# Pair weights made between attention items, keys turned back by TensorE, probability transposes alternating with attending products

### Which function is being tuned?

```python
def _L0_xattn_ref(x, latents, ...):
    x = layer_norm(x, ln_m_g, ln_m_b)              # context tokens
    lat = layer_norm(latents, ln_l_g, ln_l_b)      # already normalised once
    q = lat @ Wq
    kv = jnp.concatenate([x, lat], axis=1) @ Wkv   # 768 keys
    k, v = jnp.split(kv, 2, axis=-1)               # 16 heads each
    dots = jnp.einsum('bhid,bhjd->bhij', q, k) * dim_head ** -0.5
    attn = jax.nn.softmax(dots, axis=-1)
    out = jnp.einsum('bhij,bhjd->bhid', attn, v)
    return out.transpose(0, 2, 1, 3).reshape(b, m, heads * dim_head) @ Wout

x = x + _L0_xattn_ref(ctx, _layernorm(x), ...)
x = x + _L0_ffn_ref(_layernorm(x), ...)            # 8 experts, top 2, linear
x = x + _L1_xattn_ref(_layernorm(x), ctx, ...)     # one head, gated
x = x + _L1_ffn_ref(_layernorm(x), ...)            # 8 experts, top 2, gelu
```

### What was edited?

The weights of pair 0 and the keys of batch 0 alone are made ahead of the first item. The first eight items take two heads of each batch in turn, so that the keys of batches 1 to 3 are made among the items; the weights of pairs 1 to 7 are made among the items as well, in bank 7. The keys are normalised on ScalarE, transposed, scaled and shifted per partition in the copy from PSUM, and TensorE transposes them back for the attending products (`keys_back`, through `PT_PS`). The six transposes of a half and the nine attending products that followed them are now issued alternating. Loads are split and reordered, buffers shared, and loops written out. The core of the diff:

```diff
+        keys_items, keys_back_items = {2: 2, 4: 3}, {0: 0, 3: 2, 5: 3}
+        WT_PS = bank(7, 0, 3 * P).rearrange("p (a n) -> p a n", a=3)
+        AB_PS = bank(7).rearrange("p (h a n) -> p h a n", h=2, a=2)
...
@@ tensor
+            def keys_back(b):
+                pe.wait_ge(keysT_copied, 2 * b + 2)
+                if b:
+                    pe.wait_ge(probsT_low_ready, 2 if b == 1 else 4 * b - 3)
+                for i in range(KT):
+                    last = transpose(PT_PS[:, i * P:(i + 1) * P], early[:, b * NK + i * P:b * NK + (i + 1) * P])
+                last.then_inc(kv_made, 1)
...
-            def probs_T(n, j, first):
+            def probs_T_waits(n, j):
                 pe.wait_ge(probs_ready, n * 2 + (j + 1))
-                if not first:
+                if n or j:
                     pe.wait_ge(probsT_low_ready, n * 2 + j)
...
+            def probs_T_tile(j, i):
+                return transpose(PT_PS[:, i * P:(i + 1) * P], probs[:, j, i * P:(i + 1) * P])
...
+            def attend_term(n, i, k):
+                b, (ph, pl) = batch_of(n), (probs_slot(n, w) for w in range(2))
+                keys, p = ((kvh, ph), (kvh, pl), (kvl, ph))[k]
+                return mm(Y_PS, keys[:, b, i, :], p[:, i, :], start=i == 0 and k == 0,
+                          stop=i == KT - 1 and k == 2, skip_group_check=True)
...
+            def probs_T_and_attend(n, j, m, half):
+                probs_T_waits(n, j)
+                attend_waits(m, half)
+                for i in range(3):
+                    probs_T_tile(j, 2 * i)
+                    attend_term(m, 3 * half + i, 0)
+                    turned = probs_T_tile(j, 2 * i + 1)
+                    if i == 2:
+                        turned.then_inc(probsT_made, 1)
+                    attend_term(m, 3 * half + i, 1)
+                    last = attend_term(m, 3 * half + i, 2)
+                if half:
+                    last.then_inc(attended_made, 1)
...
+            keys_T(0, 0)
+            pair_T(0)
+            keys_T(0, 1)
+            pair_AB(0, 0)
+            pair_AB(0, 1)
+            queries(0)
+            for n in range(ITEMS):
+                scores(n, 0)
+                if n in keys_items:
+                    keys_T(keys_items[n], 0)
+                    keys_T(keys_items[n], 1)
+                if n in keys_back_items:
+                    keys_back(keys_back_items[n])
+                if n == 1:
+                    probs_T(0, 1)
+                if n >= 2:
+                    probs_T_and_attend(n - 1, 1, n - 2, 1)
+                if n + 1 < ITEMS:
+                    queries(n + 1)
+                scores(n, 1)
+                if n in pairs_T:
+                    pair_T(pairs_T[n])
+                if n in pairs_AB:
+                    pair_AB(pairs_AB[n], 0)
+                    pair_AB(pairs_AB[n], 1)
...
+                if n:
+                    probs_T_and_attend(n, 0, n - 1, 0)
+                else:
+                    probs_T(0, 0)
+                if n >= 2:
+                    project(n - 2)
```

More of the change, by code:

```diff
@@ L53, in transformer_program @@
         ctx_sb = sb("ctx_sb", [P, B, CT, D])
[L54 to L58, removed]
+        ln_cols = sb("ln_cols", [P, 4])
+        early = sb("early", [P, B * KT * D])
+        kvf = early[:, :].rearrange("p (b i d) -> p b i d", b=B, i=KT)
+        kv = sb("kv", [P, 2, B, 2, NK], F16)
+        kvh, kvl = (kv[:, 0, :, i, :].rearrange("p b (i d) -> p b i d", i=KT) for i in range(2))
+        kth, ktl = (kv[:, 1, :, i, :] for i in range(2))
         w0 = sb("w0", [P, 4 * HEADS * DH])
@@ L141, in transformer_program @@
         PT_PS = ps[:, 4:6, :].rearrange("p a n -> p (a n)")
[L144 removed]
+        WT_PS = bank(7, 0, 3 * P).rearrange("p (a n) -> p a n", a=3)
+        AB_PS = bank(7).rearrange("p (h a n) -> p h a n", h=2, a=2)
+        KEYS_PS = (bank(5, 0, SQ), bank(4))
         Y_PS = bank(6, 0, SQ)
@@ L229, in hidden_bank, with head_of, batch_of, item_before @@
             return (7, 3, 6, 2)[f] if g is None else (2, 3, 6)[(g * FT + f) % 3]
[L231 to L236, removed]
+        def head_of(n):
+            return n % 2 if n < PAIR_ITEMS else n // B
+        def batch_of(n):
+            return n // 2 if n < PAIR_ITEMS else n % B
+        def item_before(n):
+            return max((m for m in range(n) if batch_of(m) == batch_of(n)), default=None)
+        def pair_T_item(p):
+            return 2 if p == 1 else PAIR_ITEMS * (p - 1) + 1
+        def pair_AB_item(p):
+            return 6 if p == 1 else PAIR_ITEMS * (p - 1) + 4
+        pairs_T = {pair_T_item(p): p for p in range(1, NPAIR)}
+        pairs_AB = {pair_AB_item(p): p for p in range(1, NPAIR)}
+        keys_items, keys_back_items = {2: 2, 4: 3}, {0: 0, 3: 2, 5: 3}
+        def probs_slot(n, w):
+            return ptT[:, n % PT_SLOTS, w * KT * SQ:(w + 1) * KT * SQ].rearrange("p (i q) -> p i q", i=KT)
+        def keys_tiles(part):
+            return part.rearrange("p (i d) -> p i d", i=KT)
         block = ctx.enter_context(nc.Block())
@@ L264, in _ @@
+            for e in range(E):
+                half_in(e, 0)
+                half_in(e, 1)
+            for e in range(E):
+                half_out(e, 0)
+                half_out(e, 1)
             for e in range(2):
@@ L269, in _ @@
                 load(sp, b2d[t * E:(t + 1) * E, t, :], A["L1_ffn_b2"], b2_loaded)
[L271 to L275, removed]
+            for e in range(2, E):
+                sp.wait_ge(expert_wT_made, 2 * e - 2)
+                load(sp, w1n[:, e % 2, :, :], w1_v[:, e, :, :], w1_loaded[e % 2])
+                load(sp, w2n[:, e % 2, :], w2_v[:, e, :], w2_loaded[e % 2])
             for c in range(2, 4):
@@ L325, in _ @@
[L325 to L339, removed]
@@ L427, in _ @@
-            weights_T(0)
-            for p in range(NPAIR):
-                if p + 1 < NPAIR:
-                    weights_T(p + 1)
-                else:
-                    queries_high(0, 0)
-                act.wait_ge(pair_ab_made, p + 1)
-                nc.scalar.copy(ab_all[:, 2 * p:2 * p + 2, 0::2, :], AB_PS[p % 2]).then_inc(pair_ab_high_ready, 1)
-                if p % 2:
-                    keys_T_high(p // 2, 0)
-                    keys_T_high(p // 2, 1)
-                if p % 2 and p + 1 < NPAIR:
-                    kv_high(p // 2)
@@ new lines, in keys_T, with normalise_keys @@
+            def keys_T(b, k):
+                lo, hi = KEY_PARTS[k]
+                act.wait_ge(keysT_made, 2 * b + k + 1)
+                g = 2 - 2 * k
+                nc.scalar.activation(early[:, b * NK + lo:b * NK + hi], KEYS_PS[k], ACT.Identity,
+                                     bias=ln_cols[:, g + 1:g + 2], scale=ln_cols[:, g:g + 1]).then_inc(keysT_copied, 1)
+            def normalise_keys(b, k, count):
+                act.wait_ge(key_shift_ready, count)
+                for i in (range(CT, KT), range(CT))[k]:
+                    m = b * KT + i
+                    src = ctx_sb[:, b, i, :] if i < CT else x_cur[:, QT * b + i - CT, :]
+                    nc.scalar.activation(kvf[:, b, i, :], src, ACT.Identity, bias=shift[:, m:m + 1],
+                                         scale=rstd[:, m:m + 1]).then_inc(keys_normalised, 1)
@@ L453, in attended_high @@
-            def attended_high(n, k):
-                act.wait_ge(attended_made, n + 1)
-                nc.scalar.copy(yh[:, k % 2, :], Y_PS).then_inc(attended_high_ready, 1)
-            def item(n, k, start=3, last=False):
-                if start >= 1:
-                    probs_T_high(n - 1, k - 1, 1)
-                exponentials(n, k, 0, start == 0)
-                if start == 0:
-                    kv_high(B - 1)
-                if start >= 2:
-                    attended_high(n - 2, k)
-                if not last:
-                    queries_high(n + 1, k + 1)
-                probs_T_high(n, k, 0)
-                exponentials(n, k, 1, start == 0)
@@ L473, in _, with probs_T_high @@
-            for k in range(8):
-                item(k, k, start=min(k, 3))
-            with act.Fori(1, ITEMS // 8 - 1) as p:
-                for k in range(8):
-                    item(p * 8 + k, k)
-            for k in range(8):
-                item(ITEMS - 8 + k, k, last=k == 7)
+                                     accum_out=den[:, 2 * (n % 8) + j, :]).then_inc(probs_ready, 1)
+            def probs_T_high(n, j):
+                act.wait_ge(probsT_made, n * 2 + (j + 1))
+                nc.scalar.copy(probs_slot(n, 0)[:, :, j * P:(j + 1) * P],
+                               PT_PS[:, 0:NK].rearrange("p (i q) -> p i q", i=KT)).then_inc(probsT_high_ready, 1)
@@ new lines, in _ @@
+            keys_T(0, 1)
+            pair_AB(0)
+            for k in range(2):
+                normalise_keys(1, k, 3)
+            queries_high(0)
+            for k in range(2):
+                normalise_keys(2, k, 4)
+            for n in range(ITEMS):
+                if n in keys_items:
```

(283 more changed lines are left out.)

431 lines of the change are left out of this document (153 added, 278 removed).

### What does the profiler show before the change?

How to read it: one execution, slowest core, us unless ns; L and a number is a source line. 1 busy time by engine, 2 the same in 40 slices (tenths; PEclk the granted TensorE clock), 3 DMA queues, 4 the chain that set the end, 5 groups by cost and what they waited for, 6 DMA issues and landing times.

```text
span 614.0 us, 13787 instructions
## 1 busy us (share of the span) xinstructions
PE 569.4 (93%) x4917; PEld 455.9 (74%) x4917; DVE 515.4 (84%) x1191; ACT 362.9 (59%) x728; POOL 60.1 (10%) x88
## 2 busy tenths in 40 slices
PE   4567999999999999999999999999998979999994
PEld 3455888888888888888888888888855758577773
DVE  2976888888888888888888888886597877999998
ACT  1436676666766667666676666765465464356542
POOL 1682000000000000000000000000053020000002
PEclk8669999999999999999999999999989998999998
DMA  8434000000000000000000000000000010112001
GB/s 221 140 105 167 2 2 1 1 2 0 0 0 0 0 0 0 0 0 0 0 0 0 0 1 1 1 1 2 2 1 1 1 62 9 35 36 69 0 2 35
DMA packets 15539, 13.83 MB, mean 23 GB/s; under 512 B 928, under 2 KB 12048, under 8 KB 15504
## 3 DMA queue, kind: packets, MB, share of 16 engines
q1 hardware_dynamic: 11248, 11.27, 5.9%
q10 hardware_dynamic: 4256, 2.10, 1.5%
HBM read 12.84 MB, written 0.52 MB: 22 GB/s over the span
## 4 chain that ended last, share of the span: by engine, by line
PE 80%; DVE 14%; ACT 2%; DMA 2%; issue 2%; ACTq 1%; POOL 1%; DVEq 0%
PE ps L1209 20%; PE ps L1134 16%; PE ps L1231 7%; PE ps L1233 7%; PE ps L1232 7%; PE ps L1491 2%; PE ps L1493 2%; PE ps L1492 2%; PE ps L1476 2%; PE ps L1478 2%; PE ps L1477 2%; DMA ctx_sb<-in_ctx 2%; DVE kvf L721 1%; PE ps L1295 1%; PE ps L1246 1%
## 5 line engine op out<-in xcount | busy, mean ns | idle before, releaser
L443 ACT CAST pth<-ps 128x768 f16<-128x768 f32 x128 | 102.3, 799 | 120.6 <-PE ps L1134 120.6
L788 DVE TENSOR_TENSOR ptl<-ps,pth 128x768 f16<-128x768 f32 x128 | 122.5, 957 | 27.1 <-ACT pth L443 26.3
L782 DVE TENSOR_REDUCE neg_max<-ps 128x1 f32<-128x768 f32 x128 | 121.3, 948 | 0.8 <-PE ps L1209 0.2
L450 ACT ACTIVATE probs<-ps,neg_max 128x768 f32<-128x768 f32 x128 | 115.7, 904 | 3.7 <-DVE neg_max L782 2.7
L1134 PE MATMUL ps<-ident,probs 128*128 128x128 f32 x812 | 111.1, 273 | 4.1 <-ACT probs L450 2.7
L1134 PEld LDWEIGHTS ps<-ident,probs 128*128 128x128 f32 x812 | 92.6, 141 | 20.6 <-ACT probs L450 3.9
L1209 PE MATMUL ps<-kv,qkh 128*128 128x512 f16 (+1 forms) x512 | 104.7, 327 | 0.9 <-ACT qkh L425 0.6
L1233 PE MATMUL ps<-pth,kv 128*128 128x256 f16 x384 | 104.7, 273 | 0.0
L1232 PE MATMUL ps<-ptl,kv 128*128 128x256 f16 x384 | 104.7, 273 | 0.0
L1231 PE MATMUL ps<-pth,kv 128*128 128x256 f16 x384 | 104.6, 273 | 0.0
L1209 PE MATMUL ps<-kv,qkl 128*128 128x512 f16 (+1 forms) x256 | 62.9, 327 | 0.0
(11 more groups left out here) (190 smaller groups left out, 989.0 us busy)
## 6 DMA issues: line engine op xcount, KB each, us to landing
w<-in_L_ffn_w_out SPq DMA_DIRECT2D x1, 2048.0 KB, 9.8
w1n<-in_L_ffn_w SPq DMA_DIRECT2D x8, 256.0 KB, 3.4
w2n<-in_L_ffn_w SPq DMA_DIRECT2D x8, 256.0 KB, 3.6
ctx_sb<-in_ctx ACTq DMA_DIRECT2D x4, 256.0 KB, 9.7
w<-in_L_xattn_Wkv SPq DMA_DIRECT2D x1, 768.0 KB, 10.9
x_cur<-in_x ACTq DMA_DIRECT2D x1, 512.0 KB, 4.6
w<-in_L_xattn_Wq SPq DMA_DIRECT2D x1, 384.0 KB, 9.2
w<-in_L_xattn_Wout SPq DMA_DIRECT2D x1, 384.0 KB, 10.5
```

Source lines behind the costliest of these rows:

```text
L443: nc.scalar.copy(pth[:, k % 2, :, j * P:(j + 1) * P], PT_PS[:, 0:NK].rearrange("p (i q) -> p i q", i=KT)).then_inc(probsT_high_ready, 1)
L450: nc.scalar.activation(probs[:, j, :], S_PS[j][:, 0:NK], ACT.Exp, bias=neg_max[:, j:j + 1], accum_out=den[:, 2 * (k % 8) + j, :]).then_inc ...
L782: nc.vector.tensor_reduce(neg_max[:, j:j + 1], S_PS[j][:, 0:NK], op=ALU.max, axis=AX.X, negate=True).then_inc(max_ready, 1)
L788: nc.vector.tensor_tensor(ptl[:, k % 2, :, q], PT_PS[:, 0:NK].rearrange("p (i q) -> p i q", i=KT), pth[:, k % 2, :, q], ALU.subtract).then ...
```

### How long did it take before?

| | us |
|---|---|
| median of three runs | 615.3 (614.93 to 615.59) |
| span of the profiled execution | 614.0 |
| TensorE (PE) busy | 569.4 (93%) |
| VectorE (DVE) busy | 515.4 (84%) |
| ScalarE (ACT) busy | 362.9 (59%) |
| GpSimd (POOL) busy | 60.1 (10%) |
| TensorE share of the chain that ended last | 80% |

### Faster or slower?

The edit cost 20.8% of the run time.

The changed kernel takes 743.2 us (743.06 to 744.02, three runs) against 615.3: the ratio is 1.208, 95% interval 1.206 to 1.210. It is 128 us slower. The profiled execution took 743.06 us with a span of 741.2.

A forecast was written before the change was run, and what follows sets the result against it. TensorE was taken to set the pace before, the ring through one PSUM buffer after. 615.3 + 75 (ring) - 20 (start) + 8 (weights and keys) = 678, a few pieces hidden, so 675.0 us, range 632 to 692.

The forecast's parts named there:

- a longer ring through the transposes' one PSUM buffer: Head attention: transposes, ScalarE copy, VectorE subtraction grow from 2.78 to 3.54 us per half and set the pace, +75 us.
- an earlier start: Before the first item: with only one pair and one batch made ahead, first scores come sooner, some 20 us less.
- weights and keys between the items: Among the items: seven pairs' weights and the keys return there, adding some 8 us.
- a few of these hidden: Between items: some weight and key pieces fall inside TensorE's new waits, taking the sum from 678 to 675.0 us.
- TensorE's instructions keep their pace: TensorE in head attention: alternating keeps its work the same, transposes and products already following each other at 0.109 us.
- the copy starts later: ScalarE's copy of turned tiles: seven attending products ahead of the sixth transpose delay it by 0.76 us.
- the waits are the same: Transposes and attending products: alternating leaves the waits unchanged, with the ring taking 0.60 us more per half, +75 us.
- the rest of the change: Outside the alternation: 20 us less at the start against 8 us more between items, 12 us of gain.
- The way it could have ended faster: Head attention: copies keep up behind the later transposes, so only the start counts, about 602 us; chance of faster 0.13.

### Why the direction was right and the size was not

**The main cause.** The forecast was 675 us, range 632 to 692: 75 us more for a longer ring through the transposes' one PSUM buffer, 20 us less for an earlier start, 8 us more for weights and keys between the items, and a few of these hidden. It took 743.2. Putting the transposes and the attending products in alternating order is 113 to 118 of the 128 us: undoing it alone in the changed kernel gave 630.4 us instead of 743.2, and doing it alone in the kernel before gave 734.1 instead of 616.3. An item takes 4.20 + 3.59 = 7.79 us in place of 5.89, in 62 items 118 us.

**Right: TensorE's instructions keep their pace, but the copy starts later.** The prediction said that alternating saves nothing, since f32 transposes and f16 products already followed each other at 0.109 us, and that seven products ahead of the sixth transpose delay ScalarE's copy by 0.76 us. The trace after shows the same 0.109 us spacing, and the sixth transpose 1.34 us after the first in place of 0.55.

**Right: the one PSUM buffer's ring takes over.** Six transposes, ScalarE's copy and VectorE's subtraction must be done before the next six transposes may write. This ring was predicted at 3.54 us per half in place of 2.94; it measures 3.59 us in the change and 3.55 us with the alternation kept in every second half only (682.6 us against 630.4 without it, of which some 8 us are dips of TensorE's clock). At 0.65 us in each of 124 halves it is 81 us, where 75 were forecast.

**Wrong: "the waits are the same", so that the ring would be the whole price, 75 us.** Each instruction's waits did stay the same; what the prediction missed is where they stand. TensorE starts its instructions in the order of the program, and alternating needs the products' inputs before the second instruction. So the products' wait for their own PSUM (VectorE's subtraction of the item before the last) moved ahead of all six transposes in every second half. Kept alone, with nothing alternating, that wait makes this half 3.42 us in place of 2.95 and the kernel 23.6 us slower (654.0 against 630.4). Together with the late transpose it adds up, 3.42 + 0.76 = 4.18 against 4.20 us measured, because the subtraction itself follows the late transpose through ScalarE's queue: the trace shows the copy of the tiles at 312.25, the exponentials at 312.94, the copy of the attended products at 313.83, its subtraction at 314.24 and the next transposes at 314.80. Against two halves at the ring's 3.59 us it is (4.20 - 3.59) x 62 = 38 us more; 81 + 38 = 119, where the alternation alone in the kernel before cost 117.8.

**Wrong in size and sign: the rest of the change, forecast at 12 us of gain, loses 14.** Without the alternation the kernel took 630.4 us beside 616.3. The early start is there and more: 26 us at the first scores (16.32 instead of 42.49) where 20 were forecast. But by item 8 the lead is 5.6 us, since the first eight items now carry the keys and the first weights, and by the last scores it has become a lag of 14.5. The 8 us for weights and keys between items were forecast without a working. The weights of seven pairs cost 25.4 us by leaving them out, 3.6 a pair; with them left out the first eight items, which then carry the keys alone, still took 65.5 us in place of 50.0. TensorE waits 0.64 us for the queries' low half before each piece may write the shared bank, and the serial steps of a piece stand between the scores and the next transposes. In part they were hidden in TensorE's new waits, as forecast: over items 8 to 60, which hold six pairs' weights, the changed kernel took 421.7 us, 16.6 more than 52 items of 7.79, where with the alternation undone the pieces cost 20.4 (326.5 against 306.2). That is most of the difference between 113 and 118 us.

**The way it could have ended faster,** the ring not binding and only the start counting (602 us), needed both costs to be absent: with the alternation undone and the weights of seven pairs left out the kernel takes 605.0 us.

### What carries over to other kernels?

Before two streams of one in-order engine are interleaved, write down for each of them which wait stood ahead of it alone: afterwards every wait stands ahead of both. If the streams already follow each other without a gap there is nothing to win, and the one whose result others wait for belongs first. When a ring through a single buffer hides by only 0.16 us, any delay of the last instruction before its reader shows, less those 0.16 us, once for each turn. Work moved out of a start into a full pipeline costs its waits on shared banks as well as its own time.

### What did the runs show of the hardware that was not expected?

TensorE's granted clock dipped from 1.00 to 0.50, 1.2 GHz, in items 8 to 60: five times in the kernel that alternates in every second half only (mean 0.98 from 96 to 400 us), twice in the changed kernel (from 136 to 140 and from 200 to 206 us), and not at all in the kernel with the alternation undone (mean 1.00). By the lengths of the items it fell in, a dip cost 1.6 to 1.7 us in the first of these kernels, 1.0 and 1.4 in the changed one. In the first of these kernels one followed a stretch of 2 us in which TensorE was busy for 0.60, in the changed kernel another did (198 to 200 us, 0.60). But a stretch as idle did not always bring one: in the changed kernel TensorE was busy for 0.62 us of the two from 264 to 266, and the clock stayed at 1.00. Where no weight piece was made, from 308 to 324 us, TensorE was busy for 12.97 us of 16 with the clock at 1.00, so the short waits of every half did not bring it down there.
